# A decoder-style block on one core: where the first item of the second attention is prepared and computed

**Profiler page.** The page is one execution under the profiler, slowest core; times in us unless marked ns, Lnnn a source line. Parts: engine busy times, 40 slices in busy tenths (PEclk is TensorE's granted clock), DMA queues, the critical chain, the costliest instruction groups (busy, mean ns, idle before and its releaser), DMA issues.

```text
span 1837.5 us, 28928 instructions
## 1 busy us (share of the span) xinstructions
PE 1716.7 (93%) x10240; PEld 1198.7 (65%) x10240; DVE 1556.7 (85%) x2966; ACT 1084.5 (59%) x1898; POOL 819.7 (45%) x871
## 2 busy tenths in 40 slices
PE   6788779999996999999999699999999999999999
PEld 3566547666664666676675377777777777764554
DVE  6899978999999889999999587777777778868885
ACT  4799858968998211111111476666566666537887
POOL 3100003121320367766666476666666666763110
PEclk9899989999998999999999799999999999999999
DMA  7665024301343133322323533232323232140001
GB/s 260 235 206 187 24 71 148 97 8 52 104 120 121 45 109 98 83 62 67 75 73 89 166 91 93 65 87 73 96 64 91 68 81 58 41 138 7 24 24 41
DMA packets 81438, 167.22 MB, mean 91 GB/s; under 512 B 9104, under 2 KB 35984, under 8 KB 78096
## 3 DMA queue, kind: packets, MB, share of 16 engines
q1 hardware_dynamic: 78752, 161.39, 29.5%
q10 hardware_dynamic: 2544, 4.00, 0.6%
HBM read 110.83 MB, written 37.75 MB: 81 GB/s over the span
## 4 chain that ended last, share of the span: by engine, by line
PE 74%; DVE 10%; ACT 9%; issue 3%; POOL 2%; DMA 1%; SPq 1%; ACTq 0%; DVEq 0%
PE ps L2017 6%; PE ps L1977 5%; PE ps L1600 4%; PE ps L2026 4%; PE ps L2071 3%; PE ps L2072 3%; PE ps L2073 3%; PE ps L1180 3%; PE ps L2028 3%; ACT marks L447 3%; PE ps L1559 3%; PE ps L2027 3%; PE ps L765 3%; PE ps L1561 3%; PE ps L786 3%
## 5 line engine op out<-in xcount | busy, mean ns | idle before, releaser
L2213 POOL TENSOR_SCALAR E<-E,ri 128x512 f32<-128x512 f32 x256 | 396.8, 1569 | 198.2 <-DVE ri L2143 198.2
L1810 POOL TENSOR_TENSOR R<-R,R 128x512 f32<-128x512 f32 x128 | 163.3, 1299 | 142.1 <-DVE R L1754 142.1
L1986 ACT ACTIVATE E<-ps,nm 128x512 f32<-128x512 f32 x256 | 175.3, 691 | 85.3 <-DVE nm L1993 85.3
L2088 ACT ACTIVATE TH<-ps 128x512 fp32r<-128x512 f32 x256 | 140.2, 601 | 144.3 <-PE ps L2017 144.3
L2137 DVE TENSOR_TENSOR TL<-ps,TH 128x512 fp32r<-128x512 f32 x256 | 165.3, 685 | 33.1 <-ACT TH L2088 31.8
L1659 ACT ACTIVATE KH<-ps 128x512 fp32r<-128x512 f32 x64 | 38.3, 598 | 257.4 <-PE ps L1584 244.4
L1120 POOL TENSOR_SCALAR sc<-sc,gs 128x1 f32<-128x1 f32 x32 | 15.1, 473 | 379.3 <-DVE sc L1005 197.8
L1993 DVE TENSOR_REDUCE nm<-ps 128x1 f32<-128x512 f32 x256 | 162.6, 678 | 17.4 <-PE ps L1977 17.4
L2017 PE MATMUL ps<-CST,E 128*128 128x128 f32 x1024 | 135.9, 275 | 12.1 <-POOL E L2213 9.7
L2017 PEld LDWEIGHTS ps<-CST,E 128*128 128x128 f32 x1024 | 119.5, 141 | 33.3 <-POOL E L2213 14.3
L996 DVE SCALAR_TENSOR_TENSOR U<-fTH,sc,ps 128x512 f32<-128x512 f32 x128 | 95.1, 744 | 41.3 <-PE ps L1191 28.5
(11 more groups left out here) (246 smaller groups left out, 4741.6 us busy)
## 6 DMA issues: line engine op xcount, KB each, us to landing
wr<-in_wff SPq DMA_DIRECT2D x24, 1024.0 KB, 5.4
aw<-in_wff SPq DMA_DIRECT2D x48, 512.0 KB, 4.2
scratch<-QS SPq DMA_DIRECT2D x128, 128.0 KB, 2.4
QR<-scratch SPq DMA_DIRECT2D x64, 256.0 KB, 3.8
KS<-KP SPq DMA_DIRECT2D x64, 256.0 KB, 4.0
keys<-KST SPq DMA_DIRECT2D x32, 256.0 KB, 3.0
KR<-keys SPq DMA_DIRECT2D x32, 256.0 KB, 3.9
wscr<-awb SPq DMA_DIRECT2D x24, 256.0 KB, 2.3
```

What stands on the lines that cost most here:

```text
L1810: e.tensor_tensor(Q.r1[:, z, c, :], Q.r1[:, z, c, :], ask_r2(Q, n)[:, c, :], ALU.add).then_inc(S_["radd"].sem, 1)
L1986: e.activation(A.e[:, x % EB, :], K.PS[x % 4][:], ACT.Exp, bias=A.nm[:, c], accum_out=A.sm[:, c]).then_inc(S_["exp"].sem, 1)
L2213: e.tensor_scalar(A.e[:, z, :], A.e[:, z, :], A.ri[:, x % 8:x % 8 + 1], None, ALU.mult).then_inc(S_["pl"].sem, 1)
```

**Starting point.**

| what | us |
|---|---|
| median of 3 runs | 1838.93 |
| lowest and highest run | 1836.05, 1840.77 |
| the profiled execution | 1839.29 |
| its span | 1837.5 |
| TensorE busy, of the span | 1716.7 |
| VectorE busy | 1556.7 |
| ScalarE busy | 1084.5 |
| GpSimd busy | 819.7 |

**Task.**

```python
q_hk = (hidden_q @ Wq.T).reshape(B, S, 16, 128)
q_big = einsum('bshk,hkq->bshq', q_hk, w_kc_q)          # 384 wide
q_big = q_big * cos_q + rotate_half(q_big) * sin_q
q_r = einsum('bshq,hqr->bhsr', q_big, W_qr)             # 64 wide
k_r = einsum('bld,hdr->bhlr', kv_r, W_kr)
attn = softmax(einsum('bhsr,bhlr->bhsl', q_r, k_r))
ctx_c = einsum('bhsl,bld->bhsd', attn, kv_r)
ctx_lat = einsum('bhsd,hkd->bhsk', ctx_c, w_kc_kv)
out = ctx_lat.reshape(B, S, 2048) @ Wo.T
```

**Modification.**

1. The first two pairs of keys (p = 0 and 1) are loaded at steps 40 and 42 of the queries' stage, straight into `A.kp[:, p, 1]`, split at 43 to 46 and swapped at 46 and 48. The two first query loads are issued at step 61.
2. The tiles are laid out anew, so that these keys and queries lie on places that are free by then; in the queries' stage `WR`, `WK` and `R2` move, and the two first loads of `WR` go from step 0 to step 3, behind all turns.
3. TensorE's order at the seam becomes: second 62, score (0,0), third 29, second 63, third 30, score (0,1), fold 0, turn 0, third 31, then turn 1, fold 1, score 1 and on as before. Third products 29, 30 and 31 get banks 2, 5 and 6.
4. VectorE: maxima 0 and 1 ahead of rotation 62, reciprocals 0 and 1 ahead of rotation 63, the low of pair 31 behind the lows of turns 0 and 1. ScalarE: exponentials 0 and 1 ahead of the high of pair 29. GpSimd: scaling of row tile 0 ahead of the adds of n = 63.
5. `attend_sync` fetches the weights of a fold first, then queries, then keys; `attend_loads` no longer holds keys 0 and 1 and queries 0 and 1, and loads keys 2 to 4.

```diff
@@ asks_sync
-        if step == 0:
+        if step == 3:
+            w.wait_ge(S_["qtr"], NT)
             projections(0)
             projections(1)
...
-        if step == 65:
-            swap_halves(e, w, K, A, 0)
+        if step in (40, 42):
+            fetch_keys(e, w, K, A, (step - 40) // 2)
+        if step in (46, 48):
+            swap_halves(e, w, K, A, (step - 46) // 2)
+        if step == 61:
+            fetch_queries(e, w, K, A, 0)
+            fetch_queries(e, w, K, A, 1)
@@ third_bank
-    return K.PS[2 if p == 31 else 1]
+    return K.PS[{29: 2, 30: 5, 31: 6}.get(p, 1)]
@@ asks_scalar
+        if step == 65:
+            power(e, w, K, A, 0)
+            power(e, w, K, A, 1)
...
-        if step == 65:
-            key_high(e, w, K, A, 0)
-        if step == 67:
-            power(e, w, K, A, 0)
-            power(e, w, K, A, 1)
+        if step in (43, 45):
+            key_high(e, w, K, A, (step - 43) // 2)
@@ asks_vector
+        if step == 65:
+            most(e, w, K, A, 0)
+            most(e, w, K, A, 1)
+        if step == 66:
+            share(e, w, K, A, 0)
+            share(e, w, K, A, 1)
...
-        if step == 65:
-            key_low(e, w, K, A, 0)
-        if step == 67:
-            most(e, w, K, A, 0)
-            most(e, w, K, A, 1)
+        if step in (44, 46):
+            key_low(e, w, K, A, (step - 44) // 2)
@@ asks_gpsimd
+        if n == 63:
+            scaled(e, w, K, A, 0)
@@ fetch_queries
+    w.wait_ge(S_["wl"], ask_weight(NH - 1, 0) + 1)
+    w.wait_ge(S_["qr"], 32 if n > 1 else 0)
@@ attend_loads
-    fetch_keys(e, w, K, A, 0)
-    fetch_queries(e, w, K, A, 0)
     fetch_weights(e, w, K, A, 0)
+    fetch_weights(e, w, K, A, 1)
     w.wait_ge(S_["d_kvs"], 64)
-    fetch_weights(e, w, K, A, 1)
-    fetch_queries(e, w, K, A, 1)
...
-            fetch_keys(e, w, K, A, b + 1)
+            fetch_keys(e, w, K, A, b + 2)
@@ score
-    w.wait_ge(S_["ql"], 31 if n == 0 and z == 0 else 32)
-    w.wait_ge(S_["rope"], 0 if n == 0 and z == 0 else 64)
+    if z == 0:
+        w.wait_ge(S_["ql"], 29)
+    else:
+        w.wait_ge(S_["ql"], 30)
+        w.wait_ge(S_["rmul"], 6 * 63 + 4)
@@ attend_sync
     for step in range(64):
+        h = folded(step)
+        if h is not None and h + 2 < NH:
+            fetch_weights(e, w, K, A, h + 2)
         if step + 2 < 64:
             fetch_queries(e, w, K, A, step + 2)
...
-        h = folded(step)
-        if h is not None and h + 2 < NH:
-            fetch_weights(e, w, K, A, h + 2)
@@ attend_scalar, attend_vector, step 1, behind the copies of turns 0 and 1
+            ask_saved_high(e, w, K, K.asks, 31)
+            ask_saved_low(e, w, K, K.asks, 31)
@@ run_tensor
-    asks_tensor(e, w, K, Q, A, range(ALONE, 67))
+    asks_tensor(e, w, K, Q, A, range(ALONE, 64))
+    ask_second(e, w, K, Q, 62)
     score(e, w, K, A, 0, 0)
+    ask_third(e, w, K, Q, 29)
+    ask_second(e, w, K, Q, 63)
+    ask_third(e, w, K, Q, 30)
+    score(e, w, K, A, 0, 1)
+    fold_tensor(e, w, K, A, 0, K.PS[7])
+    attend_turn(e, w, K, A, 0)
     ask_third(e, w, K, Q, 31)
     attend_tensor(e, w, K, A, K.feed1)
```

More of the change, by code:

```diff
@@ L1373, in __init__ @@
         self.sv = at(low + 40960, [128, 2, S], F32R, "SV")
-        self.wr = at(low + 45056, [128, 2, 3, 128], F32, "WR")
+        self.wr = at(ub + 5120, [128, 2, 3, 128], F32, "WR")
 def asked(n):
@@ L1592, in ask_third @@
     w.wait_ge(S_["hl"], NT)
-    if p == 31:
-        w.wait_ge(S_["kl"], 64)
+    if p == 29:
+        w.wait_ge(S_["kl"], 63)
+    elif p == 30:
+        w.wait_ge(S_["rmul"], 6 * 62 + 4)
+    elif p == 31:
+        w.wait_ge(S_["rope"], 63)
     for c in range(3):
@@ L1825, in __init__ @@
     def __init__(self, M, low):
+        sd, wq, sv = (M.at[n] for n in ("SD", "WQ", "SV"))
         M.top = low
@@ L1830, in __init__ @@
         self.wo = M.tile([128, 2, S], F32, "WO")
-        assert M.top <= low + 32768
+        self.wv = M.tile([128, 2, 128], F32, "WV")
         M.top = low + 32768
-        self.tl = M.tile([128, 2, 4, S], F32R, "TL")
-        self.wv = M.tile([128, 2, 128], F32, "WV")
+        tl1 = M.tile([128, 4, S], F32R, "TL1")
+        assert M.top == sv
+        self.ks = M.tile([128, 2, 2, S], F32R, "KS")
+        halves = [M.tile([128, 4, S], F32R, n) for n in ("MH0", "ML0")]
+        self.e = M.tile([128, EB, S], F32, "E")
+        self.tl = [M.tile([128, 4, S], F32R, "TL0"), tl1]
+        self.mh, self.ml = ([h, M.tile([128, 4, S], F32R, n)] for h, n in zip(halves, ("MH1", "ML1")))
+        self.th = M.tile([128, 2, 4, S], F32R, "TH")
         self.nm = M.tile([128, 8], F32, "nm")
@@ L1837, in __init__, with queries @@
         self.ri = M.tile([128, 8], F32, "ri")
-        self.qr = M.tile([128, 3, 2, 256], F32R, "QR")
+        assert M.top <= sd
+        M.top = sd
         self.kp = M.tile([128, 2, 2, S], F32R, "KP")
[L1840 to L1844, removed]
         self.cl = M.tile([128, 8, S], F32R, "CL")
         self.ch = M.tile([128, 8, S], F32R, "CH")
+        assert M.top <= wq - 2048
+        M.top = wq - 2048
+        self.qr = M.tile([128, 3, 2, 256], F32R, "QR")
+def queries(A, n):
+    return A.qr[:, (n + 1) % 3]
 def item(n):
@@ L1866, in keys_at @@
 def keys_at(step):
-    return step // 2 + 1 if step % 2 == 0 and step < 62 else None
+    return step // 2 + 1 if step % 2 == 0 and 0 < step < 62 else None
 def folded(step):
@@ L1933, in swap_halves @@
     w.wait_ge(S_["sc"], 4 * (p - 1))
+    w.wait_ge(S_["d_kvs"], 64)
     for i in range(2):
@@ L1976, in score, with attend_turn @@
             r = slice(64 * u, 64 * u + 64)
-            m = e.matmul(K.PS[2 * z + u][:], A.qr[r, n % 3, a, c], k[u][r, p % 2, b, :], start=i == 0, stop=i == 2)
+            m = e.matmul(K.PS[2 * z + u][:], queries(A, n)[r, a, c], k[u][r, p % 2, b, :], start=i == 0, stop=i == 2)
     m.then_inc(S_["sc"].sem, 1)
+def attend_turn(e, w, K, A, x):
+    S_ = K.S
+    w.wait_ge(S_["pl"], x + 1)
+    w.wait_ge(S_["te"], x - 1)
+    w.wait_ge(S_["rope"], 64)
+    w.wait_ge(S_["ql"], 31 if x else 0)
+    for c in range(4):
+        m = e.transpose(K.PS[4 + x % 2][:, 128 * c:128 * c + 128], A.e[:, x % EB, 128 * c:128 * c + 128], K.ident)
+    m.then_inc(S_["tr"].sem, 1)
 def power(e, w, K, A, x):
@@ L2013, in turn @@
     def turn(x):
[L2014 to L2018, removed]
+        attend_turn(e, w, K, A, x)
     def context(n, c):
@@ L2026, in context @@
         e.matmul(PS[6][:], vh, A.th[:, n % 2, c, :], start=c == 0, stop=False)
-        e.matmul(PS[6][:], vh, A.tl[:, n % 2, c, :], start=False, stop=False)
+        e.matmul(PS[6][:], vh, A.tl[n % 2][:, c, :], start=False, stop=False)
         m = e.matmul(PS[6][:], vl, A.th[:, n % 2, c, :], start=False, stop=c == 3)
@@ L2034, in attend_tensor @@
         if 0 <= n < 64:
-            turn(4 * n)
+            if n:
+                turn(4 * n)
             turn(4 * n + 1)
         h = folded(step)
-        if h is not None:
-            w.wait_ge(S_["rope"], 64)
+        if h:
             w.wait_ge(S_["xo"], step - 6)
@@ L2043, in attend_tensor @@
         n = step
-        if n < 64:
-            if n:
-                score(e, w, K, A, n, 0)
+        if 0 < n < 64:
+            score(e, w, K, A, n, 0)
             score(e, w, K, A, n, 1)
@@ L2070, in attend_tensor @@
                 w.wait_ge(S_["ml"], made(folded, step + 1))
-                e.matmul(bank[:], ch, A.mh[:, g % 2, j, :], start=j == 0, stop=False)
-                e.matmul(bank[:], ch, A.ml[:, g % 2, j, :], start=False, stop=False)
-                m = e.matmul(bank[:], cl, A.mh[:, g % 2, j, :], start=False, stop=j == 3)
+                e.matmul(bank[:], ch, A.mh[g % 2][:, j, :], start=j == 0, stop=False)
+                e.matmul(bank[:], ch, A.ml[g % 2][:, j, :], start=False, stop=False)
+                m = e.matmul(bank[:], cl, A.mh[g % 2][:, j, :], start=False, stop=j == 3)
             m.then_inc(S_["on"].sem, 1)
@@ L2086, in high @@
         w.wait_ge(S_["tr"], x + 1)
+        w.wait_ge(S_["radd"], 192)
         w.wait_ge(S_["pv"], n - 1)
@@ L2094, in attend_scalar @@
             high(4 * n + 1)
+        if step == 1:
+            ask_saved_high(e, w, K, K.asks, 31)
         p, h = keys_at(step), folded(step)
@@ L2162, in attend_vector @@
                 most(e, w, K, A, 4 * n + x)
-            share(4 * n)
+            if n:
+                share(e, w, K, A, 4 * n)
             most(e, w, K, A, 4 * n + 3)
@@ L2178, in attend_vector @@
         if n < 64:
-            share(4 * n + 3)
+            share(e, w, K, A, 4 * n + 3)
         n = step - 2
@@ L2208, in factors @@
         rsqrt_gpsimd(e, w, pc, K.G2[:, c, 0], K.G2[:, c, 1], K.G2[:, c, 2], S_["rms"])
-    for x in range(256):
-        z = x % EB
-        w.wait_ge(S_["rec"], x + 1)
-        e.tensor_scalar(A.e[:, z, :], A.e[:, z, :], A.ri[:, x % 8:x % 8 + 1], None, ALU.mult).then_inc(S_["pl"].sem, 1)
+    for x in range(1, 256):
+        scaled(e, w, K, A, x)
         if x == 4 * 61 + 3:
```

79 lines of the change are left out of this document (47 added, 32 removed).

**Forecast.** TensorE idles and runs slow at the second attention's start, waiting for swapped keys. 15.1 - 1.6 - 0.3 = 13.2 us off the profiled 1839.29 gives 1826.1, or 1825.8 against the runs' median; range 1821.0 to 1831.0.

**Outcome.** Run time went down by 0.67%.

The changed kernel took 1826.58 us (median of 4 runs) against 1837.94 us: ratio 0.9933, 95% interval 0.9913 to 0.9952. A second set of runs, beside its own runs of the kernel before, gave 1824.89 against 1838.91 us: ratio 0.9917, interval 0.9902 to 0.9933, so 12.3 to 15.3 us by the two ratios, forecast 13.1 (1825.8 against 1838.93). One of the 4 runs, the profiled one, took 2871.5 us at a granted clock of 0.555 throughout and is left out of the ratio (the median of the other three is 1826.33), so the rows here are of an execution of the second set (`after_again`, span 1825.8 us). Lines of code have moved: L1610 is the third product (L1600 before), L2026 the score (L1977), L2037 the turn (L2017), L2005 the fold (L1959), L2208 `TL` (L2137), L2065 the scaling of `E` (L2213).

The account below looks back on a forecast made before the run.

Parts of the forecast that it names:

- Where the hole was and what it cost twice: Start of the second attention: some 20 us of TensorE idle time, longest wait 7.9 us for swapped keys, then slow matmuls.
- Moved splits, 0.3 us, cover 0.8: Key splits on VectorE in the queries' stage: cover 0.8 us, cost 0.3 us, bounds 0 and 2.5 us.
- Steps (1) to (4): Seam from score (0,0) to third product 31, which waits for GpSimd and ends at 1020.0, not 1026.88: 6.9 us won.
- Rival C: Clock falls early, from third product 30 on, making third product 31 4.4 us later: 1830.6 us, chance 0.16.
- Steps (5) and (6), the loads end last by a us: Ahead of score 2: loads land after turn 5 and fold 2 could be done; score 2 at 1031.2, 15.1 us won.
- The DMA wait of 1 to 2 us: Sign of the forecast: TensorE newly waits 1 to 2 us for loads at fold 2 or score 2, near 1031.
- rival B: Loads do not bind ahead of score 2 and the clock stays at 2.4 GHz: 1822.7 us, chance 0.15.
- Step (7), 1.6 us off for the clock: Score 2 to score 3: low clock after a sparse stretch makes this step 9.74 us, not 8.13; 1.6 us lost.
- The sum: Whole kernel: 15.1 - 1.6 - 0.3 = 13.2 us off the profiled 1839.29, forecast 1825.8 us.

Follow-up runs that it names:

- layout_only: The changed kernel with all undone but the tiles' new places, the new banks and the later `WR` loads; ratio 0.9995 to the kernel before.
- queries_first: The changed kernel with the attention's old fetch order: queries, keys, then weights of a later fold; ratio 0.9923 to the kernel before.
- third30_free: The changed kernel with third products 30 and 31 not waiting for the pair before's saved low; ratio 0.9924 to the kernel before.
- free_loads_score1: The changed kernel with third products 30 and 31 freed, fold 2 weights and queries 2 fetched earlier, score 1's first half ahead of fold 0; ratio 0.9925.
- free_loads: third30_free with fold 2's weights and queries 2 fetched ahead of pair 31's stores; ratio 0.9922 to the kernel before.

**Why the prediction was right.**

- **Where the hole was and what it cost twice**: right. `layout_only` brings the wait and its slow matmuls back, and the time with them.
- **Moved splits, 0.3 us, cover 0.8**: right in size (0.6 more wait in this profile, 0 to 1.3 over all). The upper bound, 1.25 for a split, was too low: one took 1.76. By the Trainium skill (SBUF — State Buffer, "Who interferes with whom") the one that issues first has the SBUF ports that both use for the whole instruction, and the other blocks. The trace agrees with that: the first split, ahead of its add, took 0.69 and the add 1.79, and the second, behind an add, took 1.76. The prediction's reading, that by this rule both splits would sit at 1.25 or beyond, left out which starts first.
- **Steps (1) to (4)**: right in place, and in the releaser only where the clock stayed up. Third product 31 was put 15.3 us behind the slot; 15.7 measured, 14.9 where third product 30 ran at full clock. I had it wait for GpSimd at a full clock throughout; the gap of 3 us ahead of third product 30, which left the clock at 1.00 before, mostly did not leave it there now, and 4.30 us instead of 2.79 made TensorE the later one by 0.7 us (GpSimd's last add ended 14.9 us behind the slot here too). Rival C had the cause and overrated the price: the clock was back by the score behind it.
- **Steps (5) and (6), the loads end last by a us**: wrong as a cause. I put turn 4 at 25.0 and fold 2, with its loads landed, near 28 us behind the slot; measured 25.2 and 27.1. Turn 4 waited 2.60 us for `TL`, then for `E`, and fold 2 started at once. The issues came about where I put them (queries 2 at 24.8 us behind the slot, forecast 25.1), but the loads landed sooner: queries 2 took 2.9 us and not the median 3.8 that I used, nearer to the 2.6 that the prediction set beside it, and landed at 27.7, forecast 28.9. `WO` was issued at 1030.22 and landed 2.8 us later, 0.1 us ahead of fold 2 at 1033.14, so chain and loads end almost together. In `queries_first` `WO` lands at 27.5 and fold 2 waits 1.08 us. The DMA wait of 1 to 2 us did not come, and by the prediction's own sign that is rival B; but B's other half, a clock that stays up, did not come either (0.68 in 1030 to 1035). The place of score 2, forecast 29.3, came out at 29.1, since fold 2 at the low clock took 2.05 us and filled the time I had given to the DMA. That this number fits is luck: two errors of a us each cancel.
- **Step (7), 1.6 us off for the clock**: wrong. Score 2 to score 3 took 8.17 us against 8.13 before. Fold 2 and turn 5 were slow, but the kernel before had slow ones in that place too (fold 2 there from 1044.43 to 1046.34, 1.91 us for two matmuls), so the loss was in both sides of the difference already. The seam won 15.2 us, and I had written 15.1 ahead of this term.
- **The sum**: 13.2 us forecast; 11.7 in the two profiled executions, 12.3 and 15.3 by the ratios. With the term of step (7) out, the step count gives 14.8. Both lie inside both intervals (9 to 16 and 12.3 to 18.0 us), so the times cannot choose between them; the seam's 15.2 us speaks for 14.8. The total was right with the main terms (the wait for the keys gone, third product 31 early); that it was right to a us or two owes something to a DMA wait and a clock loss that did not come as told.

**What to carry to other kernels.**

When a load, a split and a swap stand behind one another at a stage's seam, ask which of them need anything of the stage before; here moving them 20 steps ahead gave up to 9.9 of the 15.2 us, for at most 1.3 us of new waits, and reordering the seam gave the rest. Count distances from a fixed point in each trace, since executions differ ahead of the change by as much as the terms in dispute, and before taking a loss off the gain look whether the kernel before has it too. A wait that guards a buffer goes stale when the buffer gets copies of its own; here taking it out went with 1 us and a full-clock product in one trace, and with nothing that the times can tell.

**What the runs showed of the hardware.**

- The same gap of 3.03 to 3.05 us ahead of third product 30 left it at 2.79 us in three kernels (the one before, `layout_only` and `queries_first`) and at 4.22 to 5.39 in five others. The gap of 2.5 us ahead of score (0,1) had 1.00 behind it in `third30_free` and `free_loads_score1` and 0.70 in `free_loads`. The clock behind a gap of this size could not be told from the gap. With the one at the start of the queries' stage goes the length of that stage: 368.4 to 369.7 us where 640 to 660 had 1.00, 370.8 to 371.8 where it had 0.83 and each split was done at most once.
- A VectorE subtraction of 128x512 fp32 with both operands in SBUF took 0.69 us when it started ahead of GpSimd's add and 1.76 when it started behind one; the adds that started behind a split took 1.77 and 1.79 instead of 1.3.
- A load of 256 KB issued by SP at the seam took 2.8 to 4.6 us from issue to landing (`WO` 2.8 in the changed kernel, 3.5 in `queries_first`; the queries' median over all 64 is 3.6), so a forecast that hangs on 1 us of it is not safe.
